# Gate logits in another bank, one-hots in twelve operations, matrix exponential across the transition, sixteen gathers beside the window loop

### What is the reference?

```python
abel = gelu(xn @ abel_w + abel_b)
logits = xn @ gate_w_moe + gate_b_moe           # 8 experts
tw, ti = top_k(logits, 2); tw = softmax(tw)
h = gelu(einsum('bsd,edf->besf', xn, w1) + b1)
eo = einsum('besf,efd->besd', h, w2) + b2
moe = sum over the two picks of tw * eo
rot = expm(gens[0]) @ expm(gens[1]) @ expm(gens[2])   # 128x128 each
nonabel = moe @ rot
g = sigmoid(concat(abel, nonabel) @ mix_w + mix_b)
return residual + abel * (1 - g) + nonabel * g
```

### What was edited?

- The gate logits are written to bank 5, the bank of the linear attention's steps, in the second pair of batch 0 and not to bank 7 in the first. The routing steps that follow in batch 0 come one pair later.
- The one-hots are made by three VectorE operations for eight columns at once (12 in all) with broadcast inputs, in place of 64 for one column each. The row counter is float32 and no longer float16 with an odd column.
- The exponential uses bank 7, not bank 1. Its 20 steps are placed: 5 in the last five pairs of batch 3 (one a pair), 10 between the parts of the transition, 4 in the first layer of the first tile, 1 after it. Bank 7 was also used by the second batch's projection and the gelu branch: the projection goes to bank 6 and the gelu branch starts one tile later.
- 16 gathers are issued beside the window loop in place of 9: blocks 0 and 1 in pairs 22 and 23 and two blocks in each of pairs 24 to 30. 16 are issued after the loop in place of 23.

```diff
--- before.py
+++ after.py
@@ -94,7 +93,7 @@
         onehot = rt_room[:, left:left + NT * E // 2].bitcast(bf16).rearrange("p (t e) -> p t e", e=E)
         onesh = rt_room[:, left + P // 2:left + P].bitcast(bf16)
         earlier = rt_room[:, left + P:left + 3 * P // 2].bitcast(bf16)
-        iota_r = rt_room[:, left:left + P // 2 + 1].bitcast(f16)[:, 0:OFF]
+        iota_r = rt_room[:, 0:P]
         iota_b = rt_room[:, left + P // 2 + 4:left + P // 2 + 4 + NSLOT_BLK]
         count_r = rt_room[:, left + P:left + 2 * P].bitcast(i32)
         tok1 = rt_room[:, 2 * P:2 * P + NSLOT_BLK]
@@ -260,7 +259,8 @@
         ONE_HOTS = 4
         ROWS_EARLY = 6
         ROWS_AHEAD = TB * XRING
-        ROWS_BESIDE = 10
+        ROWS_AT = {22: (0,), 23: (1,)}
+        ROWS_AT.update({n: (2 * (n - 23), 2 * (n - 23) + 1) for n in range(24, 31)})
         EXPM_STEPS = EXPM_DEGREE + 1 + 2 * EXPM_SQUARINGS + 3
 
         block = ctx.enter_context(nc.Block())
@@ -542,8 +542,7 @@
                 link(nc.gpsimd.iota(count_r[:, 0:NT], pattern=[[P, NT]], base=1, channel_multiplier=1))
                 link(nc.gpsimd.tensor_copy(r1[:, 5, :], count_r[:, 0:NT]))
                 link(nc.gpsimd.iota(count_r, pattern=[[-1, P]], base=0, channel_multiplier=0))
-                link(nc.gpsimd.tensor_copy(iota_r[:, 0:P], count_r))
-                link(nc.gpsimd.memset(iota_r[:, P:OFF], 1.0))
+                link(nc.gpsimd.tensor_copy(iota_r, count_r))
                 link(nc.gpsimd.iota(count_r[:, 0:NSLOT_BLK], pattern=[[P, NSLOT_BLK]], base=0, channel_multiplier=0))
                 link(nc.gpsimd.tensor_copy(iota_b, count_r[:, 0:NSLOT_BLK]))
                 link(nc.gpsimd.iota(count_r[:, 64:128], pattern=[[0, 8], [P, 2 * TB]], base=NPICK * TOK + 1, channel_multiplier=1))
@@ -610,9 +609,9 @@
                         value_third(3)
                 if p == 7:
                     residual_bias(b)
-                if n >= NPAIR * NB - ROWS_BESIDE and n < NPAIR * NB - 1:
-                    slot_block_in(n - NPAIR * NB + ROWS_BESIDE)
-            for m in range(ROWS_BESIDE - 1, ROWS_AHEAD):
+                for m in ROWS_AT.get(n, ()):
+                    slot_block_in(m)
+            for m in range(ROWS_AT[30][-1] + 1, ROWS_AHEAD):
                 slot_block_in(m)
 
             def expert_rows_out(t, j):
@@ -697,10 +696,10 @@
             te.wait_ge(s["qk32_done"], 2)
             window_values(1)
             def logits():
-                te.wait_ge(s["wmore_in"], 16)
                 te.wait_ge(s["hF_done"], NB)
+                te.wait_ge(s["lin_free"], 1)
                 for t in range(NT):
-                    last = mm(ps[:, 7, t * E:(t + 1) * E], hF[:, t * P:(t + 1) * P], wm[:, M_GATE:M_GATE + E], start=True, stop=True)
+                    last = mm(ps[:, 5, t * E:(t + 1) * E], hF[:, t * P:(t + 1) * P], wm[:, M_GATE:M_GATE + E], start=True, stop=True)
                 last.then_inc(s["logit_ps"], 1)
 
 
@@ -829,7 +828,7 @@
                 te.wait_ge(s["one_hots_made"], c + 1)
                 for j in range(8 * c, 8 * c + 8):
                     k, t = divmod(j, NT)
-                    last = mm(ps[:, 7, k * NSLOT_BLK:(k + 1) * NSLOT_BLK], offs[:, j, 0:P], blks[:, j, :], start=(t == 0), stop=(t == NT - 1))
+                    last = mm(ps[:, 7, k * NSLOT_BLK:(k + 1) * NSLOT_BLK], offs[:, j, :], blks[:, j, :], start=(t == 0), stop=(t == NT - 1))
                 if c == ONE_HOTS - 1:
                     last.then_inc(s["rank_ps"], 1)
 
@@ -846,9 +845,9 @@
 
             def expm_steps():
                 gen = wm[:, M_GEN * P:(M_GEN + NG) * P].rearrange("p (i c) -> p i c", c=P)
-                o = ps[:, 1, 0:NG * P].rearrange("p (i c) -> p i c", c=P)
+                o = ps[:, 7, 0:NG * P].rearrange("p (i c) -> p i c", c=P)
                 te.wait_ge(s["expm_seed"], 1)
-                te.wait_ge(s["max_taken"], 2 * NPAIR * NB)
+                te.wait_ge(s["negmaxT_done"], NHALF)
                 for i in range(NG):
                     yield_last = nc.tensor.transpose(o[:, i, :], gen[:, i, :], ident[:, :])
                 yield yield_last
@@ -928,24 +927,23 @@
                         scores_for_exp(b, p, g)
                         if h + 2 < NHALF:
                             scores_for_max(h + 2, i4, g)
-                        if b == NB - 1 and p >= 1:
-                            expm_step()
                     n = b * NPAIR + p
                     if n >= 1:
                         values(*divmod(n - 1, NPAIR))
 
+                    if b == 0 and p == 2:
+                        te.wait_ge(s["logit_made"], 1)
                     if p != 1:
                         linear(b * LIN_STEPS + p - (p > 1))
-                    elif b >= 1:
+                    elif b == 0:
+                        logits()
+                    else:
                         te.wait_ge(s["lin_free"], LIN_STEPS * b + 1)
                         outputs_transposed(b - 1)
                     if b + 2 < NB:
                         if p == 0:
                             te.wait_ge(s["negmaxT_done"], 2 * b + (2 if b == 0 else 1))
-                            if b == 0:
-                                logits()
-                                te.wait_ge(s["logit_made"], 1)
-                            else:
+                            if b == 1:
                                 te.wait_ge(s["rank_taken"], 1)
                             queries(b + 2, 7)
                         if p == (1 if b == 0 else 2):
@@ -979,7 +977,7 @@
                         slots_inverted(ONE_HOTS - 1)
                     if b == NB - 1:
                         beside_last_batch(p)
-                        if p >= 1:
+                        if p >= 3:
                             expm_step()
 
 
@@ -1005,21 +1003,30 @@
             te.wait_ge(s["p1_done"], 2 * NPAIR * NB)
             for b in range(NB - 1):
                 gate(b, 2 + b)
+            expm_step()
             values(NB - 1, NPAIR - 1)
+            expm_step()
             te.wait_ge(s["lin_free"], LIN_STEPS * NB)
             outputs_transposed(NB - 1)
+            expm_step()
             te.wait_ge(s["pv_taken"], NPAIR * NB)
             project(0, 6)
+            expm_step()
             te.wait_ge(s["oT_done"], NB)
             x_turned(0)
-            te.wait_ge(s["ex_done"], EXPM_STEPS)
+            expm_step()
             gate_hidden(NB - 1, 1)
-            te.wait_ge(s["negmaxT_done"], NHALF)
-            project(1, 7)
+            expm_step()
+            te.wait_ge(s["proj_added"], 1)
+            project(1, 6)
+            expm_step()
             gate(NB - 1, 0)
+            expm_step()
             te.wait_ge(s["gate_done"], 3)
             project(2, 4)
             te.wait_ge(s["gate_done"], NB)
+            expm_step()
+            expm_step()
 
 
             def first_layer(u):
@@ -1036,6 +1043,8 @@
                         mm(o, wh[:, u % 2, w], xh[:, u % 2, :], start=True, stop=False)
                         mm(o, wh[:, u % 2, w], xl[:, u % 2, :], start=False, stop=False)
                         mm(o, wl[:, u % 2, w], xh[:, u % 2, :], start=False, stop=True).then_inc(s["h_ps"], 1)
+                        if u == 0:
+                            expm_step()
 
             def second_layer(u):
                 if u >= 1:
@@ -1087,7 +1096,8 @@
                 if u < NTILE:
                     first_layer(u)
                 if u == 0:
-                    te.wait_ge(s["proj_added"], 1)
+                    expm_step()
+                    te.wait_ge(s["proj_added"], 2)
                     project(NB - 1, 6)
                 if u == NTILE:
                     second_layer(u - 1)
@@ -1097,11 +1107,11 @@
                     second_layer(u - 1)
                 if u >= 2:
                     rotated(u - 2, 1)
-                if u < 3 * NB:
-                    if u >= 1:
-                        te.wait_ge(s["gb_done"], u)
+                if 1 <= u <= 3 * NB:
+                    if u >= 2:
+                        te.wait_ge(s["gb_done"], u - 1)
                     else:
-                        te.wait_ge(s["proj_added"], 2)
+                        te.wait_ge(s["ex_done"], EXPM_STEPS)
                     next(gelu_steps).then_inc(s["gb_ps"], 1)
             assert next(gelu_steps, None) is None and next(ex_steps, None) is None
 
@@ -1368,9 +1378,9 @@
 
                 if u + 1 < NTILE:
                     second_high(u + 1)
-                if u < 3 * NB:
-                    b, j = divmod(u, 3)
-                    act.wait_ge(s["gb_ps"], u + 1)
+                if 1 <= u <= 3 * NB:
+                    b, j = divmod(u - 1, 3)
+                    act.wait_ge(s["gb_ps"], u)
                     if j == 0:
                         A(ab[:, b % 2, :], ps[:, 7, :], ACT.Gelu, bias=vcol(V_ABEL)).then_inc(s["gb_done"], 1)
                     else:
@@ -1583,11 +1593,13 @@
                     dve.wait_ge(s["max_taken"], 2 * HP * 4)
```

(50 more changed lines are left out.)

### What does the profiler show before the change?

The page is one execution under the profiler, slowest core; times in us unless marked ns, Lnnn a source line. Parts: engine busy times, 40 slices in busy tenths (PEclk is TensorE's granted clock), DMA queues, the critical chain, the costliest instruction groups (busy, mean ns, idle before and its releaser), DMA issues.

```text
span 423.4 us, 7035 instructions
## 1 busy us (share of the span) xinstructions
PE 308.4 (73%) x2375; PEld 244.9 (58%) x2375; DVE 304.6 (72%) x663; ACT 248.8 (59%) x394; POOL 272.4 (64%) x298
## 2 busy tenths in 40 slices
PE   1366679887876857849699996899999999893000
PEld 0243357776555646638466774678888888672000
DVE  3896942996399849999834468989888988662047
ACT  3297353857476757427743574798888879760000
POOL 6027682679568985244944477777777777777860
PEclk9995956969698888797879998999999999997555
DMA  8869410005200160000013001345355787311173
GB/s 179 157 160 234 111 52 2 2 0 154 77 4 2 53 178 3 6 0 6 14 16 109 14 15 37 100 101 156 103 148 102 132 119 103 98 52 55 45 200 99
DMA packets 29074, 33.84 MB, mean 80 GB/s; under 512 B 5936, under 2 KB 21793, under 8 KB 29040
## 3 DMA queue, kind: packets, MB, share of 16 engines
q1 hardware_dynamic: 25198, 25.50, 23.4%
q0 software_dynamic: 3840, 7.90, 10.5%
q10 hardware_dynamic: 2, 0.00, 0.0%
HBM read 17.04 MB, written 6.06 MB: 55 GB/s over the span
## 4 chain that ended last, share of the span: by engine, by line
PE 35%; DVE 26%; POOL 12%; issue 9%; DMA 8%; SPq 6%; ACT 2%; DVEq 0%; POOLq 0%; ACTq 0%
POOL expert_rows L624 6%; DVE nm L1613 4%; DMA expert_rows<-yo,rt_room 4%; SPq L296 2%; DVE qk L1588 2%; DVE ot L1683 2%; SPq L311 2%; PE ps L719 2%; PE ps L722 2%; POOL xt L566 2%; DVE k L1587 2%; PE ps L1054 2%; PE ps L1055 2%; PE ps L1053 2%; PE ps L1036 2%
## 5 line engine op out<-in xcount | busy, mean ns | idle before, releaser
L584 POOL TENSOR_TENSOR p<-pe,p 128x512 f16<-128x512 f32 x64 | 74.9, 1178 | 59.7 <-ACT pe L1295 32.7
L624 POOL DMA_INDIRECT expert_rows<-yo,rt_room x60 | 60.1, 1001 | 18.3 <-issue 15.8
L566 POOL DMA_INDIRECT xt<-z_rows,rt_room x60 | 60.4, 1006 | 16.8 <-issue 15.6
L1295 ACT ACTIVATE pe<-ps,small 128x512 f32<-128x512 f32 x64 | 44.1, 690 | 33.2 <-PE ps L748 33.0
L1613 DVE TENSOR_REDUCE nm<-ps 128x4 f32<-128x512 f32 x64 | 42.3, 685 | 29.5 <-PE ps L722 29.0
L719 PE MATMUL ps<-bs,identh 128*128 128x512 bf16 x64 | 30.3, 474 | 23.2 <-DVE nm L1613 15.1
L1295 ACT ACTIVATE p<-ps,small 128x512 f16<-128x512 f32 x64 | 44.2, 691 | 0.0
L743 PE MATMUL ps<-idr,bt_r 128*128 128x256 f32 x128 | 37.7, 380 | 6.9 <-DMA q_even<-mvz 4.0
L1891 DVE TENSOR_TENSOR hidl<-ps,hidh 128x1024 fp32r<-128x1024 f32 x30 | 36.3, 1219 | 7.3 <-ACT hidh L1367 7.3
L1364 ACT ACTIVATE ps<-ps,bias 128x512 f32<-128x512 f32 x60 | 37.4, 662 | 0.8 <-PE ps L1038 0.5
L1367 ACT ACTIVATE hidh<-ps 128x1024 fp32r<-128x1024 f32 x30 | 30.8, 1027 | 1.0
(11 more groups left out here) (327 smaller groups left out, 888.2 us busy)
## 6 DMA issues: line engine op xcount, KB each, us to landing
wr<-in_w_cat SPq DMA_DIRECT2D x15, 512.0 KB, 3.9
k<-ks SPq DMA_DIRECT2D x18, 128.0 KB, 2.4
q_even<-qz SPq DMA_DIRECT2D x6, 256.0 KB, 4.2
q_odd<-qz SPq DMA_DIRECT2D x6, 256.0 KB, 5.8
q_even<-qz SPq DMA_DIRECT2D x12, 128.0 KB, 2.4
q_odd<-qz SPq DMA_DIRECT2D x12, 128.0 KB, 2.3
back<-expert_rows SPq DMA_DIRECT2D x4, 258.0 KB, 4.6
hidl<-expert_rows SPq DMA_DIRECT2D x4, 258.0 KB, 5.4
```

Of the source, the lines that this page charges most:

```text
L566: nc.gpsimd.indirect_dma_start(xt[:, t % XRING, i, :], None, z_rows, bass.IndirectOffsetOnAxis(ap=from_row[:, m:m + 1], axis=0)).then_inc( ...
L584: nc.gpsimd.tensor_tensor(p2[:, n % 2, c], pe[:, n % 2, c], p1[:, n % 2, c], ALU.subtract).then_inc(s["p2_done"], 1)
L624: nc.gpsimd.indirect_dma_start(expert_rows, bass.IndirectOffsetOnAxis(ap=to_row[:, t * TB + i:t * TB + i + 1], axis=0), yo[:, t % YRING, i ...
L1295: A(buf[:, n % 2, g * 512:(g + 1) * 512].rearrange("p (i a c) -> p i a c", a=2, c=BQ), src, ACT.Exp, bias=small[:, 1:2]).then_inc(s[done], 1)
```

### How long did it take before?

| what | value |
|---|---|
| median of the timed runs | 421.22 us |
| the profiled execution, time / span | 425.4 us / 423.4 us |
| busy TensorE / VectorE / ScalarE / GpSimd | 308.4 / 304.6 / 248.8 / 272.4 us |
| mean granted clock of TensorE (1 is full) | 0.864 |
| batches 0 and 1, batch 2, batch 3 (start to end) | 58 to 158, 158 to 203, 203 to 250 us |
| gathers after the last pair, up to the first scatter | 27, 254.9 to 290.6 us |
| first product of the expert loop on TensorE | 268.8 us |
| last indirect scatter starts | 398.9 us |
| a VectorE operation on two inputs of 128x1024 | 1.22 us |
| GpSimd's two subtractions of a pair | 2.3 us |

### What was expected?

GpSimd in the expert loop was taken to set the kernel's end, which moves with the first tile's rows plus at most 4 us of queueing. Terms -4 -6 -7 +11 gave -6 us: 415 us predicted, range 405 to 425 us.

### Faster or slower?

Change in run time: -0.75%.

The changed kernel takes 419.24 us (median of 20 runs, 416.62 to 421.0), the kernel before in the same sessions 422.49 us (20 runs, 419.47 to 425.61). The ratio is 0.9925 with a 95% interval of 0.9899 to 0.9952: 3.2 us or 0.75% faster.

What follows compares the result with a forecast made beforehand.

Steps and rivals of the forecast that it cites:

- The one-hots in batch 2: In the third batch, 12 large VectorE operations replacing 64 gain 6 us; TensorE's 34.6 us and GpSimd then bound it.
- The last batch: Moving 15 of 20 exponential steps out frees some 14 us, but GpSimd needs about 40 us: 7 us gained.
- The transition and the first tile: They receive 15 exponential steps, 25 us in a row; part hides in existing waits, so 11 us are charged.
- The queue before the first scatter: Seven fewer gathers after the window loop let GpSimd finish the remaining 20 before the first tile's rows: 4 us gained.
- The logits' move: Moving the gate logits was counted as nothing in the predicted sum.

### Why was the prediction right in its direction and wrong in its size?

The main cause of the outcome: the moved matrix exponential costs more than it saves, and so takes back most of what the other parts gain. With the exponential alone put back into the last batch the kernel took 414.28 us, 5.0 us less than the changed kernel; with the one-hots alone put back it took 425.88 us, 6.6 us more. The change as a whole gave 3.2 us. The forecast was 6.2 us, so the direction and most of the mechanism were right, and two terms of the sum were off. Term by term, in the traces:

- The one-hots in batch 2 were to gain 6 us, since VectorE was busy nearly throughout. That held: batch 2 went from 48.7 to 42.8 us, VectorE's busy time in it from 46.6 to 40.2 us, and putting the 64 operations back costs 6.6 us by the medians and 4.9 us by the ratios to the kernel before. The forecast added up durations ("at least 17.7 us" for 64 operations, 9.5 us for 12). The records of small operations overlap (two neighbours start 0.17 or 0.22 us apart and are noted with 0.25 and 0.30 us), so undisturbed ones take less than such a sum; six that took 0.6 to 1.2 us each made up for it. Of the 8.2 us less work that the two sums promise 6.4 us were seen. The clock had a share that is not isolated: it was 0.83 in batch 2 before, 0.87 after and 0.81 with the 64 operations back, which is worth at most 2.7 us between before and after. The large comparison of 1024 elements took 1.224 us each time. The Trainium skill, "VectorE: DVE Perf Modes", section "The TRN2 errata — SBUF-src ops pay a fixed extra latency per instruction", gives (N + 151)/0.96 ns for an fp32 addition of two tensors, by which 1024 elements take an estimated 1.224 us. This trace agrees.
- The last batch was to gain 7 us and to be bound by GpSimd at about 5 us a pair. It gained 8.2 us, and in the last three pairs GpSimd ran without a wait at 4.7 us a pair. With nine gathers beside the loop in place of sixteen the batch is 5.6 us shorter still, of which up to 3.3 us can be the clock's (1.00 against 0.91). So the extra gathers took part of what the freed TensorE time offered.
- The transition and the first tile were to cost 11 us, since part of the 15 moved rounds would hide in waits. This step failed in its size: they cost 13.0 us (47.0 us from the last pair to the first rows in place of 34.0), and 12.3 us against the run with the exponential put back. Less hid than was forecast. With 12 of the 15 steps left out, 11.5 us came back, 0.96 us a step of the 1.7 us that one round takes. TensorE was busy for 7.5 of the 11.5 us and idle for 4.0: it also waited, 5.0 us in all, for VectorE's part of a step. The miss of 2.0 us is small beside what like code shows: the same stretch took 45.9 us with the one-hots put back and 48.9 us with nine gathers beside the loop.
- The queue before the first scatter was to gain 4 us, on the ground that 60 scatters and 24 gathers then follow at a fixed rate of GpSimd. This step failed too, and by more. The 3.5 us came at the first scatter (4.2 us behind the rows before, 0.7 us after), but the stretch of the scatters grew from 108.3 to 110.5 us. A tile's rows are ready in two halves, 4.5 us apart in the first tile, and GpSimd, without a backlog, waited 2.2 us for the second half, as much as the stretch grew. In the kernel before there was no such wait, as the gathers that were still queued held the first scatter back until 290.6 us, after the second half's copy had begun at 290.3 us. The term was worth 1.3 us, not 4. Nor did it come from the moved gathers: with nine beside the loop in place of sixteen the first scatter again came 0.7 us behind the rows, and the time was 418.06 us, no worse, because in the changed kernel GpSimd sits idle for 19.5 us before the first scatter. The end of the last batch, 16 us earlier while the rows came only 3.3 us earlier, had already emptied the queue. With the exponential put back GpSimd was idle there for 6.9 us only; seven gathers more at 1.27 us would overfill that by 2 us (an estimate from these two figures), so in that kernel the moved gathers may be worth something. No run shows it.
- The logits' move was counted as nothing. Batches 0 and 1 were 2 us shorter in the trace after (98.2 and 96.2 us), but the same stretch took 93.9 to 96.7 us in the traces of five kernels that have the move. The clock goes with it (0.83 before, 0.87 in four of the five, 0.90 in the shortest), so whether the move gives anything is not settled.

In the traces the sum is -2.2 - 5.9 - 8.2 + 13.0 - 3.5 + 2.2 - 0.4 = -5.0 us (batches 0 and 1, batch 2, last batch, transition and first tile, first scatter, scatters, tail), the difference of the two spans. The medians differ by 3.2 us only: the profiled execution of before took 425.4 us, 2.9 us above its median, and that of after 420.2 us, 1.0 us above. The rest of the gap to the forecast is in the two terms named, 2.7 us for the queue and 2.0 us for the transition, set off in part by 1.2 us more in the last batch and by the 2.2 us of batches 0 and 1.

TensorE's clock does not decide the cost of the moved steps. In the first tile after the change the granted clock was 0.93 over 23.2 us and 1.00 before. The drop lies in one stretch, where TensorE ran at the 1.2 GHz level for most of 4 us after it had been busy for about half of the 6.5 us ahead of it:

```profile
266.00:270.00 4.00, 1.91 (x15) 1.58 (x14) 3.33 (x9) 2.74 (x4) 0.00 (x0) 1.00 0.00 0
270.00:272.50 2.50, 1.25 (x6) 1.06 (x7) 2.50 (x3) 0.22 (x1) 0.00 (x0) 1.00 0.00 0
272.50:276.50 4.00, 4.00 (x12) 3.13 (x11) 3.53 (x6) 3.59 (x6) 0.00 (x0) 0.57 0.42 125
```

It cost at most 4 x (1 - 0.57) = 1.7 us, a part of the 13 us. With 12 steps left out the clock over the first tile was 0.91, lower still, and 11.5 us came back all the same.

### What carries over to other kernels?

Work moved off a busy stage is paid again where it lands, unless its engine is idle there through a wait that another engine's work fills. Price a step of a chain between two engines by its pass on the engine whose order it enters and by the waits for its other half: here each step cost 0.96 us of its 1.7 us, in a transition in which TensorE was busy for 11.5 of 15.3 us.

Price what the move gives by what bounds the stage afterwards. In the last batch the 15 steps had cost only 0.4 to 0.55 us each (6.3 to 8.2 us in all), because that batch also got seven more gathers on GpSimd, which then bounded it. With nine gathers beside the loop the batch is 13.8 us shorter than before the change, of which up to 3.6 us can be the clock's (0.92 and 1.00), so there the same steps are worth 0.7 to 0.9 us each.

And when an engine has a backlog, removing the backlog gains only up to its next wait: look at what the queue had covered (here 2.2 of 3.5 us), and at whether another part of the change empties the queue anyway.

### What did the runs show of the hardware?

- An indirect DMA of 128 rows mostly occupies GpSimd for 0.94 to 0.97 us and the next one starts 0.30 us after it, gathers and scatters alike, so they follow each other every 1.25 to 1.3 us even where nothing is waited for.
- Small VectorE operations in a row overlap in the trace: with the 64 one-hot operations back, neighbours noted with 0.25 and 0.30 us start 0.17 and 0.22 us apart. What such operations cost is read from the union of their records, not from count times duration.
- The four comparisons of 480 elements took 0.65 us at best and 1.61 us at worst, with a mean of 0.91 us; those of 1024 elements took 1.22 us every time. What held the small ones up was not isolated.
- Single executions of one kernel scatter by 4 us here (416.62 to 421.0 us), and batches 0 and 1 alone took 93.9 to 96.7 us in kernels with like code there, so the length of a stage in one trace is good to about 2 us (an estimate from these figures).
